# Second layer's feed-forward: matrices loaded into the attention's rooms, first rows normalised in its tail, work split by halves of features

## The chip, the cores and the metric

The kernel runs on one core of one Trainium2 chip. The metric is the device time of one execution in microseconds (us), the lower the better. It is compared by the median of several runs.

## The reference, cut to what matters

Two layers act on x, 4 sequences of 1024 tokens with 256 features. The first is a recurrent mixer with a gated feed-forward. The second, in which the change lies, is an attention block with its own feed-forward, and then a mixture of experts. The changed step is the feed-forward inside the second layer's attention block:

```python
conn = skip + src2                       # src2: differential attention, projected by Wo, plus bo
h2 = _layernorm(conn, ln2_g, ln2_b)
src3 = jax.nn.relu(h2 @ W1.T + b1) @ W2.T + b2
return conn + src3
```

W1 is 1024 x 256 and W2 is 256 x 1024, all in fp32.

## The kernel before, in words

PE, DVE (VectorE), ACT (ScalarE), POOL (GpSimd) and SP each run a list of instructions in program order and wait for one another with semaphores. The program is a row of blocks; a block ends with a barrier of all engines, so the last engine to finish sets the start of the next block. The second layer runs `attention` (L946) and `mlp` (L1487) for each of two halves h of the tokens: attention(0), mlp(0), attention(1), mlp(1), each one block, and then `moe`. A half has 16 tiles of 128 tokens, four from each of four batches b. c.H1 holds the half's running sum.

Attention goes through 16 rounds of eight positions. In a round SP spreads K into Kbd (L1068), PE makes the scores (L1299), DVE and ACT and POOL turn them into probabilities in T, POOL's `normalize` (L1116) writes them out, and POOL and ACT spread V into Vbd. Kbd, Vbd and T belong to the attention's own memory and are given back at its end. After the rounds comes a tail: PE transposes the results, DVE and ACT normalise them (L1468 to L1473), and PE multiplies them by Wo (L1372) in two groups of four products, PR[0] and PR[1]. DVE adds each product to H1 (L1480); these eight additions are the last work of the block. Before each product PE waits in `bank_free` (L1241) until the bank used six jobs earlier has been emptied.

`mlp` works in split arithmetic: an fp32 operand is held as a rounded high part (written by ACT) and a low part (the difference, written by DVE in the helper `low_part`, L52), and `product3` (L45 to L47) adds three products. Its block opens with SP loading w1, w2 and b2 (L1528 to L1530). DVE's `look` (L1652, L1656) takes mean and variance of a batch's four tiles, POOL makes the reciprocal root (L1547, L1549), DVE's `normalize` writes xhat (L1664), PE's `turn` transposes it (L1601), and ACT's `by_feature` (L1562) scales it into the high part of hT and into h_in, for each of two halves k of the features. DVE's `h_split` takes hT's low part in one instruction over both halves. ACT's casts L1577 and L1580 make the high parts of w1 and w2, DVE their low parts. Then PE runs 32 steps (four batches, eight blocks m of the 1024 inner features): `up` makes f1 (it waits for `h_low` at m = 0), ACT's `bend` (L1572, L1573) applies the relu, DVE's `r_split` takes the low part, and two steps later `down` adds to f2, which opens each batch with b2's row (L1621). `turn`, `by_feature`, `look`, `h_split` and `normalize` of the next batches are placed by hand between these steps. At the start DVE's order is: look(0), look(1), normalize(0), low part of w1, h_split(0), normalize(1), low part of w2 and of b2's rows, and then the steps.

Of the kernel before, what the change touches and what calls it, by code (L numbers as in the profile page):

```python
# [15 lines left out]
P = 128  # L16
# [5 lines left out]
TH = B * TJ  # L22
# [922 lines left out]

def attention(c, h, own):  # L946
# [33 lines left out]
    Kbd = c.sb("Kbd", [P, 2, 4, G8, NH], ctx=own)  # L980
    Vbd = c.sb("Vbd", [P, 2, TH, P], ctx=own)
    T = c.sb("T", [P, 3, 4 * G8, NH], ctx=own)
# [38 lines left out]
    dve_order, pool_order, tail_order = sem("dve_order"), sem("pool_order"), sem("tail_order")  # L1021

# [13 lines left out]
    with nc.Block() as block:  # L1036
# [26 lines left out]
        def _(sp):  # L1063
# [11 lines left out]
            for i in range(2, GB):  # L1075
                sp.wait_ge(s_ready, upto(i - 2))
                spread_k(i, i % 2)

        @block.gpsimd
        def _(pool):  # L1080
# [8 lines left out]
            for n in range(8):  # L1089
                rstd(n)  # L1090
                if n == 1:
                    order.did(pool.memset(top[:], FMAX))
                    pool.memset(Kbd[:], 0.0).then_inc(blank, 1)
# [38 lines left out]
            for i in range(GB + 1):  # L1132
# [349 lines left out]


FF = 1024


def mlp(c, h, own):  # L1487
# [10 lines left out]
    stats = c.sb("stats", [P, 2, TJ, 6], ctx=own)
    mv = c.sb("mv", [P, 2, TJ, 2], ctx=own)
    ve = c.sb("ve", [P, TJ], ctx=own)  # L1500
    rs = c.sb("rs", [P, 2, TJ], ctx=own)
    xhat = c.sb("xhat", [P, 2, TJ, DM], ctx=own)
    h_in = c.sb("h_in", [P, 2, KD, TJ * P], ctx=own)
# [7 lines left out]
    w1_loaded, w2_loaded, stats_ready, rstd_ready, xhat_ready = sem("w1_loaded"), sem("w2_loaded"), sem("stats"), sem("rstd"), sem("xhat")  # L1511
# [814 lines left out]
```

## Time and profile before

| what | us |
|---|---|
| median of three runs (1339.1, 1339.77, 1345.51) | 1339.77 |
| the profiled execution | 1340.57 |
| its span, first to last instruction | 1338.6 |
| PE busy | 1074.4 |
| DVE busy | 825.8 |
| ACT busy | 648.3 |
| POOL busy | 382.1 |

All times in rows are counted from the start of the span. An instruction's row gives its start, its duration, the engine, the line in the kernel, the operation, what it writes and reads, and in square brackets how long the engine had been idle before it and what ended the wait. "x4" means that four like instructions are merged into the row. The helper's line L52 stands for every low part, whatever it is for; the names tell which: `ml_w` is w1 or w2, `ml_hT` the normalised rows, `ml_rT` the relu's output, `l_H` H1. The page's chain of waits that ended last starts at 1154.7 us, in the mixture of experts.

### The profile page before, as it was taken

The numbers are of one execution on the slowest core, as the hardware profiler recorded it, in microseconds if no ns is written. First come the engines' busy times: TensorE is split into PE (matmuls) and PEld (weight loads), VectorE is DVE, ScalarE is ACT, GpSimd is POOL, SyncE is SP. The second block draws the span as 40 slices with busy tenths as digits, with TensorE's granted clock in tenths as the row PEclk, the third lists the DMA queues.
The fourth block names the chain that finished last, engine by engine and source line by source line (L and its number), as shares of the span: only waits on it lengthen the run. The fifth ranks groups of instructions, "written<-read, shape, count | busy, mean of one in ns | idle before, by whom it ended". The sixth has DMA issues, their size and how long they took to land. (4 is left out here: it accounts for less than half of the span.)

```text
span 1338.6 us, 23715 instructions
## 1 busy us (share of the span) xinstructions
PE 1074.4 (80%) x9343; PEld 887.3 (66%) x9344; DVE 825.8 (62%) x1468; ACT 648.3 (48%) x1094; POOL 382.1 (29%) x319
## 2 busy tenths in 40 slices
PE   6969996997965778756999577775689957599996
PEld 5658886997962466645898247664579857366664
DVE  6786645657468559955554855995555475344443
ACT  6555514425323447862563244787265345333332
POOL 1000002013033339940000332995000030144442
PEclk9989997998987888997899788899889955699999
DMA  8040002000000000002000000000100098534431
GB/s 272 1 133 1 1 0 98 2 1 1 1 1 0 0 21 27 23 2 67 0 1 1 1 0 17 28 26 2 63 6 1 1 335 288 171 110 123 123 125 34
DMA packets 45659, 70.50 MB, mean 53 GB/s; under 512 B 5666, under 2 KB 37171, under 8 KB 45301
## 3 DMA queue, kind: packets, MB, share of 16 engines
q1 hardware_dynamic: 39224, 45.39, 10.1%
q0 software_dynamic: 4992, 19.54, 4.7%
q10 hardware_dynamic: 1344, 4.19, 0.8%
q8 instruction: 70, 1.15, 0.4%
q14 instruction: 29, 0.23, 0.1%
HBM read 48.10 MB, written 17.73 MB: 49 GB/s over the span
## 5 line engine op out<-in xcount | busy, mean ns | idle before, releaser
L1151 ACT COPY at_area<-at_work 128x512 f32<-128x512 f32 (+1 forms) x136 | 91.1, 708 | 94.8 <-PE at_work L1259 40.2
L52 DVE TENSOR_TENSOR ml_rT<-ml_r_in,ml_rT 128x512 fp32r<-128x512 f32 x64 | 44.2, 690 | 89.7 <-ACT ml_r_in L1573 89.5
L1572 ACT ACTIVATE ml_rT<-ml_f,cols 128x512 fp32r<-128x512 f32 x64 | 44.3, 692 | 85.2 <-PE ml_f L47 85.2
L2183 PEld LDWEIGHTS moe_dn<-moe_w,moe_aT 128*128 128x128 f32 x312 | 59.3, 190 | 25.1 <-issue 19.1
L2164 PE MATMUL moe_up<-moe_w,moe_hsT 128*128 x156 | 74.7, 602 | 0.4 <-issue 0.4
L2183 PE MATMUL moe_dn<-moe_w,moe_aT 128*128 x312 | 73.8, 380 | 0.8 <-ACT moe_aT L2206 0.8
L1299 PE MATMUL at_work<-at_Kbd,at_area 32*32 32x128 f32 x2048 | 49.7, 303 | 29.4 <-DVE at_T L1436 27.1
L1259 PE MATMUL at_work<-w_qk,at_area 128*128 128x512 f32 x128 | 64.6, 663 | 9.6 <-ACT at_area L1147 9.6
L45 PE MATMUL ml_f<-ml_w,ml_rT 128*128 128x256 f32 x256 | 71.8, 281 | 0.0
L46 PE MATMUL ml_f<-ml_w,ml_rT 128*128 128x256 f32 x256 | 71.2, 278 | 0.0
L47 PE MATMUL ml_f<-ml_w,ml_rT 128*128 128x256 f32 x256 | 71.1, 278 | 0.0
L1299 PEld LDWEIGHTS at_work<-at_Kbd,at_area 32*32 32x32 f32 x2048 | 39.9, 113 | 38.5 <-issue 35.0
L1108 POOL TENSOR_TENSOR at_T<-at_mx,at_T 128x1024 f32<-128x1024 f32 x32 | 61.2, 1911 | 11.2 <-DVE at_mx L1442 11.2
L2132 POOL DMA_INDIRECT out<-moe_ys,moe_token_out x39 | 39.3, 1009 | 87.2 <-DVE moe_ys L2243 87.2
L45 PE MATMUL ffn_gp<-ffn_hT,ffn_w 128*128 128x256 f32 x192 | 56.3, 293 | 9.9 <-DVE ffn_hT L52 9.9
L1116 POOL TENSOR_TENSOR at_area<-at_T,at_Z 128x1024 f32<-128x1024 f32 x32 | 61.2, 1911 | 0.7 <-DVE at_Z L1451 0.7
L2202 ACT ACTIVATE moe_a<-moe_a 128x512 f32<-128x512 f32 x39 | 24.6, 630 | 75.6 <-DVE moe_a L2228 75.6
L1125 POOL TENSOR_TENSOR at_Vbd<-at_area,maskV 128x1024 f32<-128x1024 f32 x32 | 60.4, 1891 | 2.3 <-PE at_work L1333 2.3
L2228 DVE TENSOR_TENSOR moe_a<-moe_up,moe_b 128x512 f32<-128x512 f32 x39 | 27.0, 692 | 55.2 <-PE moe_up L2164 55.2
L695 ACT ACTIVATE ffn_G<-ffn_gp,cols 128x256 f32<-128x256 f32 x72 | 30.2, 470 | 62.5 <-PE ffn_gp L47 62.5
L45 PE MATMUL ml_f<-ml_hT,ml_w 128*128 128x512 f32 x128 | 52.0, 406 | 8.4 <-DVE ml_hT L52 8.4
L1259 PEld LDWEIGHTS at_work<-w_qk,at_area 128*128 128x128 f32 x128 | 26.6, 214 | 43.5 <-issue 29.0
(321 smaller groups left out, 3347.5 us busy)
## 6 DMA issues: line engine op xcount, KB each, us to landing
moe_w<-in_moe_w SPq DMA_DIRECT2D x16, 512.0 KB, 10.6
row_dram<-X SPq DMA_DIRECT2D x16, 512.0 KB, 5.1
at_Kbd<-at_area SPq DMA_DIRECT2D x128, 32.0 KB, 1.8
ml_w_in<-in_w SPq DMA_DIRECT2D x4, 1024.0 KB, 6.3
row_dram<-moe_hrow SPq DMA_DIRECT2D x8, 512.0 KB, 7.7
X<-in_x SPq DMA_DIRECT2D x6, 512.0 KB, 9.6
rows<-mod_rows_dram SPq DMA_DIRECT2D x1, 3072.0 KB, 11.4
w_ffn<-in_w_ffn SPq DMA_DIRECT2D x1, 2048.0 KB, 15.8
```

The source lines that it names most:

```text
L45: pe.matmul(out, lhs[0], rhs[0], start=start, stop=False)
L46: pe.matmul(out, lhs[0], rhs[1], start=False, stop=False)
L47: return pe.matmul(out, lhs[1], rhs[0], start=False, stop=stop)
L1108: pool.tensor_tensor(T[:, i % 3], mx[:, i % 2].unsqueeze(2).broadcast_to([P, 4 * G8, NH]), T[:, i % 3], ALU.subtract).then_inc(t_ready, 1)
L1116: pool.tensor_tensor(PN[:, i % 2].rearrange("p k n a -> p n k a"), T[:, i % 3].rearrange("p n (k a) -> p n k a", k=2), Z[:, i % 2].unsquee ...
L1125: pool.tensor_tensor(Vbd[:, s].rearrange("p t (G d) -> p t G d", d=DV)[:, :, BY_ACT:, :], VT[:, i, :, :].unsqueeze(2).broadcast_to([P, TH, ...
L1151: return act.copy(out, in_)
L1259: last = pe.matmul(work[:, n % 6, :], tok[:, k, t, b, :], c.w_qk[:, k, :], start=(k == 0), stop=(k == KD - 1))
L1299: last = pe.matmul(SC[NH * j:NH * (j + 1), q, g2 * P:(g2 + 1) * P], QT[rows, i * G8 + g, :], Kbd[rows, s, :, g, :], start=True, stop=True)
L1572: act.activation(rT[:, n % RING, 0, :], f1[:, n % 2, :], ACT.Relu, bias=c.cols[:, col:col + 1])
L2164: last = pe.matmul(up[:, j % 2, :], hsT[:, j % 2, k, :], w1[:, bass.ds(e, 1), k, :], start=(k == 0), stop=(k == KD - 1))
L2183: last = pe.matmul(dn[:, j % 2, 0:DM], aT[:, j % 2, m, :], w2[:, bass.ds(e, 1), m, :], start=(m == 0), stop=(m == HM // P - 1))
```

## The change

Kbd, Vbd and T become views of three rooms that live through the whole second layer. In the tail of the attention w1 is loaded into Kbd's room once the last scores are made, and w2 and b2 into T's room once the last probabilities are written. DVE looks at batches 0 and 1 and normalises batch 0 between its two groups of additions, with POOL's root behind POOL's last round. In `mlp` the loads and this work fall away; xhat and h_in are views of Vbd's room. `h_split` takes each half of the features by itself, and `up` waits for each half by itself. Some semaphore counts follow from this. Declarations and repeated replacements are cut.

```diff
@@ -943,6 +943,27 @@
     dve.tensor_scalar(c.combine[:, 1, :], c.combine[:, 1, :], c.lam[:, 0:1], None, ALU.mult)
 
 
+FF = 1024
+
+
+def feed_forward_room(c):
+
+
+    c.k_room = c.sb("k_room", [P, KD * FF], ctx=c.layer1)
+    c.v_room = c.sb("v_room", [P, 2, KD * FF], ctx=c.layer1)
+    c.t_room = c.sb("t_room", [P, 3 * 1024], ctx=c.layer1)
+    MF = FF // P
+    c.w1_in = c.k_room[:].rearrange("p (k n) -> p k n", k=KD)
+    c.w2_in = c.t_room[:, 0:MF * DM].rearrange("p (m n) -> p m n", m=MF)
+    c.b2 = c.t_room[:, MF * DM:MF * DM + DM]
+    c.ff_stats = c.sb("ff_stats", [P, 2, TJ, 6], ctx=c.layer1)
+    c.ff_mv = c.sb("ff_mv", [P, 2, TJ, 2], ctx=c.layer1)
+    c.ff_ve = c.sb("ff_ve", [P, TJ], ctx=c.layer1)
+    c.ff_rs = c.sb("ff_rs", [P, 2, TJ], ctx=c.layer1)
+    c.ff_xhat = c.v_room[:, 0].rearrange("p (s t n) -> p s t n", s=2, t=TJ)
+    c.ff_h_in = c.v_room[:, 1].rearrange("p (s k n) -> p s k n", s=2, k=KD)
+
+
 def attention(c, h, own):
 
 
@@ -977,9 +998,9 @@
...
-    Kbd = c.sb("Kbd", [P, 2, 4, G8, NH], ctx=own)
-    Vbd = c.sb("Vbd", [P, 2, TH, P], ctx=own)
-    T = c.sb("T", [P, 3, 4 * G8, NH], ctx=own)
+    Kbd = c.k_room[:].rearrange("p (s t g n) -> p s t g n", s=2, t=4, g=G8)
+    Vbd = c.v_room[:].rearrange("p s (t n) -> p s t n", t=TH)
+    T = c.t_room[:].rearrange("p (s r n) -> p s r n", s=3, n=NH)
...
@@ -1075,6 +1099,13 @@
             for i in range(2, GB):
                 sp.wait_ge(s_ready, upto(i - 2))
                 spread_k(i, i % 2)
+            sp.wait_ge(s_ready, upto(GB - 1))
+            sp.dma_start(c.w1_in, c.d["w1"].rearrange("(k p) n -> p k n", p=P)).then_inc(w1_loaded, 16)
+            sp.wait_ge(norm_ready, upto(GB - 1))
+            sp.dma_start(c.w2_in, c.d["w2"].rearrange("(k p) n -> p k n", p=P)).then_inc(w2_loaded, 16)
+            sp.dma_start(c.b2, c.d["rows"][ROW["b2_attn"]:ROW["b2_attn"] + 1, :].broadcast_to([P, DM])).then_inc(w2_loaded, 16)
+            sp.wait_ge(w1_loaded, h * 16 + 16)
+            sp.wait_ge(w2_loaded, h * 32 + 32)
 
         @block.gpsimd
         def _(pool):
...
@@ -1136,6 +1167,14 @@
                     normalize(i - 1)
                 if 2 <= i < GB:
                     spread_v(i, i % 2)
+
+            for b in range(2):
+                pool.wait_ge(ff_stats_ready, h * 2 + b + 1)
+                if b:
+                    pool.wait_ge(ff_rstd_ready, h * 2 + b)
+                pool.tensor_scalar(c.ff_ve[:], c.ff_mv[:, b, :, 1], EPS, None, ALU.add).then_inc(ff_order, 1)
+                pool.wait_ge(ff_order, h * 2 + b + 1)
+                pool.tensor_tensor(c.ff_rs[:, b], c.ff_ve[:], c.mhalf[:, 0:TJ], ALU.pow).then_inc(ff_rstd_ready, 1)
 
         @block.scalar
         def _(act):
@@ -1479,9 +1518,21 @@
                     dve.wait_ge(full, h * JOBS + n + 1)
                     dve.tensor_tensor(c.H1[:, m:m + 2, :], c.H1[:, m:m + 2, :],
                                       work[:, n % 6, :].rearrange("p (q n) -> p q n", q=2), ALU.add).then_inc(empty_d, 1)
-
-
-FF = 1024
+                if u == 0:
+                    emptied_wait(dve, PR[0][3], h)
+                    for b in range(2):
+                        for t in range(TJ):
+                            last = dve.bn_stats(c.ff_stats[:, b, t, :], c.H1[:, b * TJ + t, :])
+                        last.then_inc(ff_looked, 1)
+                        dve.wait_ge(ff_looked, h * 2 + b + 1)
+                        for t in range(TJ):
+                            last = dve.bn_aggr(c.ff_mv[:, b, t, :], c.ff_stats[:, b, t, :])
+                        last.then_inc(ff_stats_ready, 1)
+                    dve.wait_ge(ff_rstd_ready, h * 2 + 1)
+                    dve.wait_ge(pv_ready, upto(GB - 1))
+                    for t in range(TJ):
+                        dve.tensor_scalar(c.ff_xhat[:, 0, t, :], c.H1[:, t, :], c.ff_mv[:, 0, t, 0:1],
+                                          c.ff_rs[:, 0, t:t + 1], ALU.subtract, ALU.mult)
 
 
 def mlp(c, h, own):
@@ -1492,15 +1543,10 @@
 
     w1 = c.sb("w1", [P, 2, KD, FF], F32R, ctx=own)
     w2 = c.sb("w2", [P, 2, MF, DM], F32R, ctx=own)
-    w1_in, w2_in = c.sb("w1_in", [P, KD, FF], ctx=own), c.sb("w2_in", [P, MF, DM], ctx=own)
-    b2, b2_row = c.sb("b2", [P, DM], ctx=own), c.sb("b2_row", [P, 2, DM], F32R, ctx=own)
+    w1_in, w2_in, b2 = c.w1_in, c.w2_in, c.b2
+    b2_row = c.sb("b2_row", [P, 2, DM], F32R, ctx=own)
     pick_in, pick = c.sb("pick_in", [P, P], ctx=own), c.sb("pick", [P, P], F32R, ctx=own)
...
+    stats, mv, ve, rs, xhat, h_in = c.ff_stats, c.ff_mv, c.ff_ve, c.ff_rs, c.ff_xhat, c.ff_h_in
...
@@ -1522,12 +1568,6 @@
         return h * STEPS + n + 1
 
     with nc.Block() as block:
-
-        @block.sync
-        def _(sp):
-            sp.dma_start(w1_in[:], d["w1"].rearrange("(k p) n -> p k n", p=P)).then_inc(w1_loaded, 16)
-            sp.dma_start(w2_in[:], d["w2"].rearrange("(k p) n -> p k n", p=P)).then_inc(w2_loaded, 16)
-            sp.dma_start(b2[:], d["rows"][ROW["b2_attn"]:ROW["b2_attn"] + 1, :].broadcast_to([P, DM])).then_inc(w2_loaded, 16)
 
         @block.gpsimd
         def _(pool):
@@ -1538,14 +1578,12 @@
             pool.memset(pick_in[64:65, :], 1.0).then_inc(pick_clear, 1)
             pool.wait_ge(pick_clear, 3 * h + 3)
 
-            for b in range(B):
-                pool.wait_ge(stats_ready, h * B + b + 1)
-                if b:
-                    pool.wait_ge(rstd_ready, h * B + b)
-                if b >= 2:
-                    pool.wait_ge(xhat_ready, h * B + b - 1)
+            for b in range(2, B):
+                pool.wait_ge(stats_ready, h * 2 + b - 1)
+                if b > 2:
+                    pool.wait_ge(rstd_ready, h * 2 + b - 2)
...
@@ -1554,7 +1592,7 @@
             def by_feature(b):
                 if b >= 2:
                     act.wait_ge(f1_ready, nth((b - 1) * MF - 1))
-                    act.wait_ge(h_low, h * B + b - 1)
+                    act.wait_ge(h_low, h * 2 * B + 2 * (b - 1))
                 for k in range(KD):
                     act.wait_ge(tp_ready, h * 2 * B + 2 * b + k + 1)
                     g, o = COL["ln2_g"] + k, COL["ln2_b"] + k
@@ -1573,13 +1611,11 @@
                 act.activation(r_in[:, n % RING, :], f1[:, n % 2, :], ACT.Relu,
                                bias=c.cols[:, col:col + 1]).then_inc(rT_ready, 1)
 
-            act.wait_ge(w1_loaded, h * 16 + 16)
-            act.copy(w1[:, 0], w1_in[:]).then_inc(w1_high, 1)
+            act.copy(w1[:, 0], w1_in).then_inc(w1_high, 1)
             by_feature(0)
-            act.wait_ge(w2_loaded, h * 32 + 32)
-            act.copy(w2[:, 0], w2_in[:]).then_inc(w2_high, 1)
+            act.copy(w2[:, 0], w2_in).then_inc(w2_high, 1)
             for q in range(2):
-                last = act.copy(b2_row[:, q, :], b2[:])
+                last = act.copy(b2_row[:, q, :], b2)
             last.then_inc(b2_high, 1)
             act.wait_ge(pick_clear, 3 * h + 3)
             act.copy(pick[:], pick_in[:]).then_inc(pick_ready, 1)
@@ -1593,8 +1629,8 @@
         def _(pe):
 
             def turn(b):
-                pe.wait_ge(xhat_ready, h * B + b + 1)
                 if b:
+                    pe.wait_ge(xhat_ready, h * 3 + b)
                     pe.wait_ge(hT_ready, h * 2 * B + 2 * b)
                 for k in range(KD):
                     for t in range(TJ):
@@ -1603,11 +1639,11 @@
 
             def up(b, m):
                 n = b * MF + m
-                if m == 0:
-                    pe.wait_ge(h_low, h * B + b + 1)
                 if n >= 2:
                     pe.wait_ge(rT_ready, nth(n - 2))
                 for k in range(KD):
+                    if m == 0:
+                        pe.wait_ge(h_low, h * 2 * B + 2 * b + k + 1)
                     last = product3(pe, f1[:, n % 2, :], [w1[:, i, k, m * P:(m + 1) * P] for i in range(2)],
                                     [hT[:, b % 2, i, k, :] for i in range(2)], start=(k == 0), stop=(k == KD - 1))
                 last.then_inc(f1_ready, 1)
@@ -1646,19 +1682,17 @@
         def _(dve):
 
             def look(b):
-                if b >= 2:
-                    dve.wait_ge(xhat_ready, h * B + b - 1)
                 for t in range(TJ):
                     last = dve.bn_stats(stats[:, b % 2, t, :], c.H1[:, b * TJ + t, :])
                 last.then_inc(dve_order, 1)
-                dve.wait_ge(dve_order, h * B + b + 1)
+                dve.wait_ge(dve_order, h * 2 + b - 1)
                 for t in range(TJ):
                     last = dve.bn_aggr(mv[:, b % 2, t, :], stats[:, b % 2, t, :])
                 last.then_inc(stats_ready, 1)
 
             def normalize(b):
-                dve.wait_ge(rstd_ready, h * B + b + 1)
                 if b >= 2:
+                    dve.wait_ge(rstd_ready, h * 2 + b - 1)
                     dve.wait_ge(tp_ready, h * 2 * B + 2 * (b - 1))
                 for t in range(TJ):
                     last = dve.tensor_scalar(xhat[:, b % 2, t, :], c.H1[:, b * TJ + t, :], mv[:, b % 2, t, 0:1],
@@ -1666,8 +1700,9 @@
                 last.then_inc(xhat_ready, 1)
 
             def h_split(b):
-                dve.wait_ge(hT_ready, h * 2 * B + 2 * b + 2)
-                low_part(dve, hT[:, b % 2, 1], h_in[:, b % 2], hT[:, b % 2, 0]).then_inc(h_low, 1)
+                for k in range(KD):
+                    dve.wait_ge(hT_ready, h * 2 * B + 2 * b + k + 1)
+                    low_part(dve, hT[:, b % 2, 1, k], h_in[:, b % 2, k], hT[:, b % 2, 0, k]).then_inc(h_low, 1)
 
             def r_split(b, m):
                 n = b * MF + m
@@ -1686,15 +1721,12 @@
                 dve.wait_ge(sum_order, h * 2 * B + i + 1)
                 dve.tensor_tensor(xs, xs, y, ALU.add)
 
-            look(0)
-            look(1)
-            normalize(0)
+            normalize(1)
             dve.wait_ge(w1_high, h + 1)
-            low_part(dve, w1[:, 1], w1_in[:], w1[:, 0]).then_inc(w1_low, 1)
+            low_part(dve, w1[:, 1], w1_in, w1[:, 0]).then_inc(w1_low, 1)
             h_split(0)
-            normalize(1)
             dve.wait_ge(w2_high, h + 1)
-            low_part(dve, w2[:, 1], w2_in[:], w2[:, 0]).then_inc(w2_low, 1)
+            low_part(dve, w2[:, 1], w2_in, w2[:, 0]).then_inc(w2_low, 1)
             dve.wait_ge(b2_high, h + 1)
             for q in range(2):
                 last = low_part(dve, b2_row[64:P, q, :], b2[64:P], b2_row[64:P, q, :])
@@ -2263,6 +2295,7 @@
         c.layer0.close()
         c.phase = "l1_"
         c.H1 = c.sb("H1", [P, TH, DM], ctx=c.layer1)
+        feed_forward_room(c)
         for h in range(HALVES):
             with ExitStack() as own:
                 attention(c, h, own)
```

## Rows read from the trace of the kernel before

**Rows 1.** First line of the page: the span of the profiled execution.
```profile
span 1338.6 us, 23715 instructions
```

**Rows 2.** Timeline of PE, first half: start us, us, instruction [idle before <- releaser].
```profile
632.14 1.97 PE L1601 MATMUL ml_tp<-ident,ml_xhat 128*128 128x128 f32 x8 [5.88 <-DVE ml_xhat L1664]
638.36 0.77 PE L45 MATMUL ml_f<-ml_hT,ml_w 128*128 128x512 f32 x1 [4.24 <-DVE ml_hT L52]
...
645.62 0.63 PE L1621 MATMUL ml_f<-ml_b_row,ml_pick 128*128 128x512 f32 x2
```

**Rows 3.** Timeline of DVE, first half, attention's tail to the feed-forward.
```profile
616.45 0.69 DVE L1480 TENSOR_TENSOR l_H<-l_H,at_work 128x512 f32<-128x512 f32 x1 [1.04 <-PE at_work L1372]
621.12 0.69 DVE L1480 TENSOR_TENSOR l_H<-l_H,at_work 128x512 f32<-128x512 f32 x1 [3.98 <-PE at_work L1372]
...
626.30 0.69 DVE L1480 TENSOR_TENSOR l_H<-l_H,at_work 128x512 f32<-128x512 f32 x1 [1.04 <-PE at_work L1372]
627.31 1.40 DVE L1652 BATCH_NORM_STATS2 ml_stats<-l_H 128x6 f32<-128x256 f32 x4 [0.32 <-PEq L1036]
...
630.74 1.35 DVE L1664 TENSOR_SCALAR ml_xhat<-l_H,ml_mv,ml_rs 128x256 f32<-128x256 f32 x4
634.30 2.29 DVE L52 TENSOR_TENSOR ml_w<-ml_w_in,ml_w 128x2048 fp32r<-128x2048 f32 x1 [2.21 <-ACT ml_w L1577]
636.99 1.22 DVE L52 TENSOR_TENSOR ml_hT<-ml_h_in,ml_hT 128x1024 fp32r<-128x1024 f32 x1 [0.39 <-ACT ml_h_in L1562]
...
641.74 0.76 DVE L52 TENSOR_TENSOR ml_b_row<-ml_b,ml_b_row 64x256 fp32r<-64x256 f32 x2
```

**Rows 4.** Timelines of DVE and PE, second half, one row of each.
```profile
963.38 1.41 DVE L1652 BATCH_NORM_STATS2 ml_stats<-l_H 128x6 f32<-128x256 f32 x4 [0.32 <-PEq L1036]
...
974.32 0.77 PE L45 MATMUL ml_f<-ml_hT,ml_w 128*128 128x512 f32 x1 [4.12 <-DVE ml_hT L52]
```

**Rows 5.** Stretches: length; busy us (instructions) of PE, PEld, DVE, ACT, POOL; PEclk, DMA, GB/s.
```profile
638.00:735.00 97.00, 95.09 (x608) 86.06 (x608) 49.13 (x88) 49.72 (x80) 4.87 (x4) 0.97 0.00 1
```

**Rows 6.** Timeline of SP's queue, first half.
```profile
549.68 11.60 SPq L1068 DMA_DIRECT2D at_Kbd<-at_area  x9
627.27 0.39 SPq L1528 DMA_DIRECT2D ml_w_in<-in_w  x1
```

**Rows 7.** View of the tile ml_w_in: its four loads.
```profile
DMA to landing us min/median/max: 5.0/6.3/7.6
```

**Rows 8.** Timeline of ACT, first half.
```profile
632.37 1.90 ACT L1577 CAST ml_w<-ml_w_in 128x2048 fp32r<-128x2048 f32 x1 [13.34 <-DMA ml_w_in<-in_w]
634.18 0.77 ACT L1562 ACTIVATE ml_hT<-ml_tp,cols 128x512 fp32r<-128x512 f32 x1
...
636.84 1.91 ACT L1580 CAST ml_w<-ml_w_in 128x2048 fp32r<-128x2048 f32 x1
```

**Rows 9.** Timeline of POOL, first half.
```profile
583.09 1.91 POOL L1116 TENSOR_TENSOR at_area<-at_T,at_Z 128x1024 f32<-128x1024 f32 x1 [0.17 <-DVE at_Z L1451]
...
629.60 1.04 POOL L1549 TENSOR_TENSOR ml_rs<-ml_ve,mhalf 128x4 f32<-128x4 f32 x1
...
657.33 1.86 POOL L1549 TENSOR_TENSOR ml_rs<-ml_ve,mhalf 128x4 f32<-128x4 f32 x1
```

**Rows 10.** Stretches of two us: the granted clock is PEclk, 1.00 being 2.4 GHz.
```profile
628.00:630.00 2.00, 0.00 (x0) 0.00 (x0) 1.97 (x10) 0.00 (x0) 0.63 (x2) 0.86 0.74 195
642.00:644.00 2.00, 2.00 (x11) 1.67 (x10) 1.19 (x3) 0.98 (x2) 0.00 (x0) 0.73 0.00 0
976.00:978.00 2.00, 2.00 (x7) 1.53 (x7) 1.97 (x2) 0.75 (x2) 0.00 (x0) 0.60 0.00 0
```

**Rows 11.** Timelines of ACT's queue and DVE where the experts' block starts.
```profile
1073.27 0.36 ACTq L1870 DMA_DIRECT2D moe_b<-in_moe_b  x1
...
1073.31 1.41 DVE L1972 BATCH_NORM_STATS2 moe_stats<-X 128x6 f32<-128x256 f32 x4 [0.30 <-PEq L1524]
```

**Rows 12.** Timeline of PE in the last rounds of the first half.
```profile
566.79 0.45 PE L1312 MATMUL at_tp<-combine,at_area 128*64 128x64 f32 x6 [1.35 <-issue]
```

More of the change, by code:

```diff
@@ L1021, in attention @@
     dve_order, pool_order, tail_order = sem("dve_order"), sem("pool_order"), sem("tail_order")
+    w1_loaded, w2_loaded = sem("w1_loaded"), sem("w2_loaded")
+    ff_looked, ff_stats_ready, ff_rstd_ready = sem("ff_looked"), sem("ff_stats_ready"), sem("ff_rstd_ready")
+    ff_order = sem("ff_order")
     def emptied_by(n, hh):
@@ L1092, in _ @@
                     order.did(pool.memset(top[:], FMAX))
-                    pool.memset(Kbd[:], 0.0).then_inc(blank, 1)
+                    pool.memset(Kbd, 0.0).then_inc(blank, 1)
             for b in range(B):
@@ L1494, in mlp @@
     w2 = c.sb("w2", [P, 2, MF, DM], F32R, ctx=own)
-    w1_in, w2_in = c.sb("w1_in", [P, KD, FF], ctx=own), c.sb("w2_in", [P, MF, DM], ctx=own)
-    b2, b2_row = c.sb("b2", [P, DM], ctx=own), c.sb("b2_row", [P, 2, DM], F32R, ctx=own)
+    w1_in, w2_in, b2 = c.w1_in, c.w2_in, c.b2
+    b2_row = c.sb("b2_row", [P, 2, DM], F32R, ctx=own)
     pick_in, pick = c.sb("pick_in", [P, P], ctx=own), c.sb("pick", [P, P], F32R, ctx=own)
[L1498 to L1503, printed above, removed]
+    stats, mv, ve, rs, xhat, h_in = c.ff_stats, c.ff_mv, c.ff_ve, c.ff_rs, c.ff_xhat, c.ff_h_in
     hT = c.sb("hT", [P, 2, 2, KD, TJ * P], F32R, ctx=own)
@@ L1510, in mlp @@
     sem = lambda n: c.shared("mlp_" + n)
-    w1_loaded, w2_loaded, stats_ready, rstd_ready, xhat_ready = sem("w1_loaded"), sem("w2_loaded"), sem("stats"), sem("rstd"), sem("xhat")
+    stats_ready, rstd_ready, xhat_ready = sem("stats"), sem("rstd"), sem("xhat")
     tp_ready, hT_ready, f1_ready, rT_ready = sem("tp"), sem("hT"), sem("f1"), sem("rT")
@@ L1539, in _ @@
             pool.wait_ge(pick_clear, 3 * h + 3)
-            for b in range(B):
-                pool.wait_ge(stats_ready, h * B + b + 1)
-                if b:
-                    pool.wait_ge(rstd_ready, h * B + b)
-                if b >= 2:
-                    pool.wait_ge(xhat_ready, h * B + b - 1)
+            for b in range(2, B):
+                pool.wait_ge(stats_ready, h * 2 + b - 1)
+                if b > 2:
+                    pool.wait_ge(rstd_ready, h * 2 + b - 2)
                 pool.tensor_scalar(ve[:], mv[:, b % 2, :, 1], EPS, None, ALU.add).then_inc(pool_order, 1)
-                pool.wait_ge(pool_order, h * B + b + 1)
+                pool.wait_ge(pool_order, h * 2 + b - 1)
                 pool.tensor_tensor(rs[:, b % 2], ve[:], c.mhalf[:, 0:TJ], ALU.pow).then_inc(rstd_ready, 1)
```

## The prediction

> **What bounds the kernel now.** I read the page's first line for the span [rows 1], then, since the chain that ended last reaches back only into the mixture of experts and says nothing of the stretch that is changed, the timelines of the engines around the step from attention to feed-forward. In the first half the last addition of the attention runs from 626.30 to 626.99 and the next block starts at 627.3; the first "up" product of the feed-forward starts at 638.36 [rows 2, 3]. These 11.4 us are almost empty on PE: one group of eight transposes, 1.97 us, and otherwise two waits, 5.88 us for DVE's xhat and 4.24 us for DVE's low part of hT. The second half repeats it: block start 963.4, first up 974.32 [rows 4]. Behind the first up PE is busy almost without a break, 95.1 of the 97 us from 638 to 735 [rows 5], so what the first up gains the whole stage gains, and the next block starts that much sooner.
>
> Two chains run side by side in the gap and end nearly together. One is the load: the w1 load is issued at 627.27 and lands 5.0 us later [rows 6, 7], then ACT's cast starts at 632.37 [rows 8]. The other is DVE: two looks (statistics) from 627.31 to 630.74, then 1.35 us of normalising, and PE's transposes at 632.14. After that all is serial: cast 1.90, four by-feature activations, 634.18 to 636.9, DVE's low part of w1, 2.29, and of hT, 1.22, which ends at 638.21 [rows 3, 8]. Removing one chain alone would leave the other: the change has to remove both, and does.
>
> **The change, part by part, first half.**
>
> *Loads.* They move to SP's queue behind the last wait on scores (w1) and on the last normalised probabilities (w2, b2). SP's last K spread is issued by 561.3 and nothing follows until 627.27 [rows 6], so no DMA stands behind them. The later of the two conditions is POOL's L1116, ending at 585.0 [rows 9]; with the slowest landing of 7.6 us [rows 7] all is there by 593, 34 us before the block ends. SP's two waits for landing are then free. Cost nothing; the cover is the 42 us of tail.
>
> *Rows normalised in the tail.* DVE gets, behind the fourth addition of the first group (ends 617.14), two looks, 3.43 us, one normalising, 1.35, and three short waits [rows 3]: it is done at about 622.0, while the next addition could start at 621.12. That one starts some 0.9 us late, and at 0.69 each the four have caught up before the last, which PE releases only at 626.30. PE does not wait for these banks: the products of the second group use banks that were emptied earlier. On POOL the root of the variance comes behind its last round; it has been idle since 585.0. In the feed-forward it took 1.04 us, and was ready 0.1 us before DVE asked [rows 3, 9]; elsewhere, beside DVE's two-input work, 1.86. Even that moves the first addition by under 1 us more. Cost nothing.
>
> *The new start.* ACT's cast starts with the block, 627.3, and ends at 629.2. Meanwhile PE transposes (1 to 2 us) and DVE normalises the second batch, 1.35, to 628.7. By-feature runs from 629.1; the four take 2.7 us, so the first feature half is there at 630.5 and the second at 631.9. DVE splits w1 from 629.25 to 631.55: now this ends last, not the activations. Then comes the hT split by halves: 0.69 (an addition of two 128x512 operands [rows 3]) in place of 1.22, which ends at 632.2, and PE follows 0.15 us later, as it did at 638.21. First up at 632.3: **6.0 us** earlier. Of this the split by halves carries about 0.9: whole, it could start only at 631.9 and would end at 633.1.
>
> *Later in the stage.* w2's cast now ends at 633.8, its split (2.29 like w1's) at 636.1; the b2 rows, 0.76, and the first r split, 0.69, end at 637.6 [rows 3]. PE comes to its first "down" 7.3 us after the first up [rows 2], at 639.6: 2.0 us of slack. The later hT splits cost DVE 2 x 0.69 for 1.22, three times a half, beside PE's steady work: nothing. The waits dropped from look and POOL were met already: nothing.
>
> *Second half.* The same 5.0 us from block start to first up gives 968.4 for 974.32: **6.0 us** [rows 4].
>
> *Clock.* The granted clock fell to 1.2 GHz in the gap: 0.86 over 628 to 630 puts the fall at 629.4, 3.2 us after the last product; 0.73 over 642 to 644 puts the rise back to 2.4 GHz at 643.1, 4.7 us after the first up. In the second half the rise is at 977.6, 3.3 us after [rows 10]. So some 8 us of ups run at half the clock, which costs 4.0 us. After the change PE is idle for about 1 us, transposes, and idle for 4 us. Bounds: none of the ups at the low clock (a gain of 4.0, since 2.4 + 1.6), or both halves as long as the longer (a loss of 0.7). I take no change, as the remaining gap of 4 us is longer than the 3.2 us after which it fell.
>
> *Sum.* 6.0 + 6.0 = 12.0 us. The profiled execution took 1340.57 us (span 1338.6), 0.8 above the median of the runs, 1339.77. It goes to 1328.6, and the median to **1327.8**.
>
> *A cost that no row of this place shows: code.* ACT and PE now act with the first instruction of the new block, where they used to wait 5 us. At another block's start ACT's first issue came at 1073.27, just ahead of DVE's first instruction, 0.30 us after its last of the block before [rows 11]: no delay, and I take none. The other end is PE's longest stall in the late rounds for which no releaser is shown, 1.35 us [rows 12]; on ACT it would cost 1.35 in each half, 2.7 in all. The Trainium skill (Runtime: NRT & Kernel Launch, Instruction fetch mechanics) says that a taken branch to a page of code outside the current window forces a fetch before execution goes on. By that rule, if the step into the block is such a branch, the cast would start late and the sum would be nearer 9; the row at 1073 speaks against it.
>
> **Rivals.**
> *Clock kept.* PE's eight transposes now lie in the middle of the gap. If they keep the clock at 2.4 GHz, another 4.0 us go: 1323.8. For it: in the first half the idle time ahead of the ups shrinks from 12 us with 2 us of work to 5 with 1 to 2. Against: the fall after 3.2 us. Chance 0.14.
>
> *Late code.* ACT's first cast 1.35 us late in each half: 1327.8 + 2.7 = 1330.5. Chance 0.13.
>
> *A wait in the tail takes the place of the one removed.* DVE's wait for POOL's root now stands ahead of the four last additions, on which the block's end hangs. With POOL late by L they end at 617.14 + 4.8 + 4 x 0.69 + L = 624.7 + L, against 626.99. So it decides from L = 2.3; every further us costs one in each half; the gain is gone at L = 8.3, and at L = 12 the time is 1327.8 + 2 x 9.7 = 1347.2, slower than before. For it: only that the wait is new in this queue. Against: POOL is idle there, and its slowest root is 0.8 us above its fastest [rows 9]. Chance 0.04.
>
> *The loads cost the rounds what they save.* The change would then only move them: four large loads of 6.3 us [rows 7]; if the last rounds ran at half pace under them, 4 x 6.3 x 0.5 = 12.6 come back: 1340.4. Against: DVE normalised in 1.35 us under the very load [rows 3], and the last rounds wait for nothing that DMA brings. Chance 0.07.
>
> **How the numbers follow.** Forecast 0.62, the rivals 0.38. The first three cases are faster by more than 0.5% (6.7 us, below 1333.1; about what a measurement of this kernel can tell from no change): 0.89, less 0.01 for the forecast's own error. Same 0.08, slower 0.04. The range takes in the clock kept, 1323.8, and late code with the clock's loss, 1330.5 + 0.7, and some 1 to 2 us on each side, because the profiled execution and the median differ by 0.8 and a shift of 6 us moves where the clock falls and rises in all that follows: 1322.5 to 1333.
>
> **What would show it.** Right: w1's load issued long before the block's end; the ACT cast within 0.4 us of the block's start; DVE's w1 split ending last before the first up; block start to first up 5.0 us in both halves; the last addition of the attention still 0.3 us ahead of the block. Wrong: a first addition of the second group so late that the last one follows it without a pause; a cast that starts over 1 us into the block; a first "down" that waits for the w2 split; rounds longer by microseconds; or ups at the half clock for much longer than 4.7 us.

## The result, and the profile after

The median went from 1342.13 us (20 runs, 1337.06 to 1346.53) to **1336.9 us** (20 runs, 1331.51 to 1340.85), both on the same chip: a ratio of 0.9956, with a 95% interval of 0.9943 to 0.997. By this ratio 5.9 us are gained, between 4.0 and 7.6, where 12.0 were forecast; the medians alone differ by 5.2. Against 1327.8 the time is 9.1 us high, outside the range up to 1333; 2.4 of these are the start, 1342.13 here where the forecast began at 1339.77. The profiled execution shows:

First line of the page, the kernel after:

```profile
span 1335.6 us, 23727 instructions
```

Timeline of all engines around the step from attention to feed-forward, first half, the kernel after (start us, us, instruction, idle before it and its releaser):

```profile
630.85 0.69 DVE L1519 TENSOR_TENSOR l_H<-l_H,at_work 128x512 f32<-128x512 f32 x1 [1.04 <-PE at_work L1411]
...
631.84 1.91 ACT L1614 CAST ml_w<-l_k_room 128x2048 fp32r<-128x2048 f32 x1 [8.25 <-PEq L1060]
631.86 1.07 PE L1637 MATMUL ml_tp<-ident,l_v_room 128*128 128x128 f32 x8 [1.05 <-PEq L1060]
631.87 1.38 DVE L1698 TENSOR_SCALAR l_v_room<-l_H,l_ff_mv,l_ff_rs 128x256 f32<-128x256 f32 x4 [0.33 <-PEq L1060]
...
633.77 2.29 DVE L52 TENSOR_TENSOR ml_w<-l_k_room,ml_w 128x2048 fp32r<-128x2048 f32 x1 [0.53 <-ACT ml_w L1614]
...
635.98 1.29 DVE L52 TENSOR_TENSOR ml_hT<-l_v_room,ml_hT 128x512 fp32r<-128x512 f32 x2
...
636.82 0.77 PE L45 MATMUL ml_f<-ml_hT,ml_w 128*128 128x512 f32 x1 [3.89 <-DVE ml_hT L52]
```

The block starts at 631.8. ACT, PE and DVE all begin with it: the cast that waited 13.34 us in [rows 8] now has only the barrier before it. DVE's low part of w1 ends at 636.06, and behind it lie the low parts of hT's two halves of the features; it is the last thing that the first of these waits for. The first up starts at 636.82, **5.0 us** after the block's start against 11.1 in [rows 2, 3]. In the second half the row is

```profile
967.62 0.77 PE L45 MATMUL ml_f<-ml_hT,ml_w 128*128 128x512 f32 x1 [3.88 <-DVE ml_hT L52]
```

also 5.0 us after its block's start (962.63), for [rows 4]. The tail that pays for it, timelines of DVE, POOL and SP in the kernel after:

```profile
621.00 0.69 DVE L1519 TENSOR_TENSOR l_H<-l_H,at_work 128x512 f32<-128x512 f32 x1 [1.04 <-PE at_work L1411]
...
625.16 1.35 DVE L1534 TENSOR_SCALAR l_v_room<-l_H,l_ff_mv,l_ff_rs 128x256 f32<-128x256 f32 x4
626.43 0.68 DVE L1519 TENSOR_TENSOR l_H<-l_H,at_work 128x512 f32<-128x512 f32 x1
627.40 0.69 DVE L1519 TENSOR_TENSOR l_H<-l_H,at_work 128x512 f32<-128x512 f32 x1 [0.29 <-PE at_work L1411]
629.13 0.69 DVE L1519 TENSOR_TENSOR l_H<-l_H,at_work 128x512 f32<-128x512 f32 x1 [1.04 <-PE at_work L1411]
```

```profile
623.94 1.04 POOL L1177 TENSOR_TENSOR l_ff_rs<-l_ff_ve,mhalf 128x4 f32<-128x4 f32 x1
```

```profile
575.83 0.39 SPq L1103 DMA_DIRECT2D l_k_room<-in_w  x1
590.76 0.37 SPq L1105 DMA_DIRECT2D l_t_room<-in_w  x1
```

The first addition of the second group runs directly behind the normalising, 626.43; from the next on DVE waits for PE again, as before. The loads are issued 56 and 41 us ahead of the block. So the gap shrank by 6.1 and 6.0 us. To see where half of this went, the profile is cut into stages (us): "gap" is block start to first up, "rest" first up to the next block's start, "step" the median time from one up and down to the next.

| profile | gap, rest: half 1 | gap, rest: half 2 | step |
|---|---|---|---|
| before | 11.09, 99.62 | 10.97, 98.99 | 2.76 |
| after | 5.00, 102.34 | 4.99, 100.87 | 2.82 |
| after, places restored | 4.98, 100.16 | 4.98, 98.88 | 2.76 |
| after, clock held | 4.99, 97.46 | 4.99, 97.45 | 2.76 |

The first two rows: 12.1 us gained in the gaps, 4.6 lost in the rest, where PE is busy almost without a break. The other stages are no witness for a few us: the first layer, whose code is the same, ends between 400.0 and 406.7 in the profiles of this study (400.5 before, 406.1 after). In the pair above this hides most of the gain in the span, and it is why the experiments are compared by stage first. Between single runs a difference of a few us therefore ranks nothing.

The loss is in every step. View of the tile rT, 660 to 720 us (duration ns min/median/max), the kernel before:

```profile
L46 PEld LDWEIGHTS ml_f<-ml_w,ml_rT x84: 187/188/193, 659.9 to 719.2; 128*128 128x128 f32 x84
L46 PE MATMUL ml_f<-ml_w,ml_rT x84: 275/277/282, 660.0 to 719.3; 128*128 128x256 f32 x84
```

and the kernel after:

```profile
L46 PE MATMUL ml_f<-ml_w,ml_rT x82: 281/283/283, 659.8 to 719.7; 128*128 128x256 f32 x82
...
L46 PEld LDWEIGHTS ml_f<-ml_w,ml_rT x82: 187/192/192, 660.1 to 720.0; 128*128 128x128 f32 x82
```

The same product of the same shape takes 283 ns for 277, its weight load 192 for 188, at the full clock in both. By their starts, the twelve products of a down take 1.432 us for 1.386, the six of an up 1.388 for 1.374 (medians). 32 steps x 0.06 = 1.9 us in each half. Timeline of PE, the first and the sixth product of a down, the up behind it and the next down, the kernel before:

```profile
701.14 0.28 PE L45 MATMUL ml_f<-ml_w,ml_rT 128*128 128x256 f32 x1
...
701.73 0.28 PE L47 MATMUL ml_f<-ml_w,ml_rT 128*128 128x256 f32 x1
...
702.52 0.39 PE L45 MATMUL ml_f<-ml_hT,ml_w 128*128 128x512 f32 x1
...
703.90 0.28 PE L45 MATMUL ml_f<-ml_w,ml_rT 128*128 128x256 f32 x1
```

and the kernel after:

```profile
701.51 0.28 PE L45 MATMUL ml_f<-ml_w,ml_rT 128*128 128x256 f32 x1
...
702.10 0.28 PE L47 MATMUL ml_f<-ml_w,ml_rT 128*128 128x256 f32 x1
...
702.94 0.40 PE L45 MATMUL ml_f<-ml_hT,ml_w 128*128 128x512 f32 x1
...
704.33 0.28 PE L45 MATMUL ml_f<-ml_w,ml_rT 128*128 128x256 f32 x1
```

The first five products of a down take 0.59 us in both. The last seven take 0.79 before and 0.84 after, 113 and 120 ns from start to start: all that a down loses is lost there.

A smaller part is the clock. Stretches of two us, the kernel after (PEclk is the last column but two, 1.00 is 2.4 GHz):

```profile
628.00:630.00 2.00, 2.00 (x11) 1.75 (x10) 0.78 (x2) 0.00 (x0) 0.00 (x0) 1.00 0.00 0
...
636.00:638.00 2.00, 1.19 (x3) 1.02 (x4) 1.27 (x3) 2.00 (x2) 0.00 (x0) 0.54 0.00 0
...
642.00:644.00 2.00, 2.00 (x12) 1.84 (x11) 0.44 (x2) 1.26 (x2) 0.00 (x0) 0.75 0.00 0
...
970.00:972.00 2.00, 2.00 (x10) 1.56 (x9) 1.97 (x3) 1.27 (x2) 0.00 (x0) 0.83 0.00 0
```

0.75 over 642 to 644 puts the rise at 643.0, 6.2 us after the first up; before it came after 4.7 [rows 10]. That costs (6.2 - 4.7) / 2 = 0.75 us here, an estimate. In the second half 0.83 over 970 to 972 puts it at 970.7, 3.1 us after the first up for 3.3, which gives 0.1 back.

### The profile page after: what moved, and what is told of

It reads as the page before. It is cut to its first block and busy times, and to the rows that moved or that the text cites. A ratio compares the mean times of both kernels' runs of the same rounds, so it can differ in the third digit from the quotient of the medians.

```text
span 1335.6 us, 23727 instructions
## 1 busy us (share of the span) xinstructions
PE 1079.7 (81%) x9343; PEld 890.1 (67%) x9344; DVE 826.8 (62%) x1476; ACT 648.9 (49%) x1094; POOL 380.2 (28%) x319
## 5 line engine op out<-in xcount | busy, mean ns | idle before, releaser
L1338 PE MATMUL at_work<-l_k_room,at_area 32*32 32x128 f32 x2048 | 48.1, 294 | 31.1 <-DVE l_t_room L1475 28.8
L45 PE MATMUL ml_f<-ml_w,ml_rT 128*128 128x256 f32 x256 | 72.5, 283 | 0.0
L47 PE MATMUL ml_f<-ml_w,ml_rT 128*128 128x256 f32 x256 | 72.4, 283 | 0.0
L46 PE MATMUL ml_f<-ml_w,ml_rT 128*128 128x256 f32 x256 | 72.4, 283 | 0.0
L1338 PEld LDWEIGHTS at_work<-l_k_room,at_area 32*32 32x32 f32 x2048 | 38.8, 110 | 39.7 <-issue 36.4
L1139 POOL TENSOR_TENSOR l_t_room<-at_mx,l_t_room 128x1024 f32<-128x1024 f32 x32 | 61.5, 1922 | 10.4 <-DVE at_mx L1481 10.4
L1147 POOL TENSOR_TENSOR at_area<-l_t_room,at_Z 128x1024 f32<-128x1024 f32 x32 | 61.5, 1923 | 1.6 <-DVE at_Z L1490 1.6
L1156 POOL TENSOR_TENSOR l_v_room<-at_area,maskV 128x1024 f32<-128x1024 f32 x32 | 60.8, 1903 | 1.7 <-PE at_work L1372 1.7
```

Source lines behind the costliest of these rows:

```text
L45: pe.matmul(out, lhs[0], rhs[0], start=start, stop=False)
L46: pe.matmul(out, lhs[0], rhs[1], start=False, stop=False)
L47: return pe.matmul(out, lhs[1], rhs[0], start=False, stop=stop)
L1139: pool.tensor_tensor(T[:, i % 3], mx[:, i % 2].unsqueeze(2).broadcast_to([P, 4 * G8, NH]), T[:, i % 3], ALU.subtract).then_inc(t_ready, 1)
L1147: pool.tensor_tensor(PN[:, i % 2].rearrange("p k n a -> p n k a"), T[:, i % 3].rearrange("p n (k a) -> p n k a", k=2), Z[:, i % 2].unsquee ...
L1156: pool.tensor_tensor(Vbd[:, s].rearrange("p t (G d) -> p t G d", d=DV)[:, :, BY_ACT:, :], VT[:, i, :, :].unsqueeze(2).broadcast_to([P, TH, ...
```

## The experiments

The theory from this profile: the change frees places in the feed-forward's memory, so its remaining tiles start elsewhere, and products are slower where their operands' starts stand in a certain way to each other. What moved, as the remainder of the start by 512 bytes in each partition: w1 and w2 from 224 to 32, while hT, r_in and rT stay at 32. So the distance, hT less w (and rT less w), goes from 320 to 0. The rival: the split by halves and the views in the rooms cost the steps, by DVE's added instructions or by reads of the same rooms. Padding tiles that nobody reads tell them apart.

**Places restored.** In the kernel after:

```diff
+    c.sb("pad_w", [P, 48], ctx=own)
     w1 = c.sb("w1", [P, 2, KD, FF], F32R, ctx=own)
...
+    c.sb("pad_h", [P, 80], ctx=own)
     hT = c.sb("hT", [P, 2, 2, KD, TJ * P], F32R, ctx=own)
```

> The changed kernel with 192 bytes of padding before the feed-forward's w1 and 320 before hT, so that the addresses of w1, w2, hT, r_in and rT have the same remainders by 512 as in the kernel before (224 for w1 and w2, 32 for hT, r_in and rT; in the changed kernel all are 32). Theory A (the operands' places in the memory set the pace of PE's products): an up-and-down step of the feed-forward takes 2.76 us as in the kernel before, not the 2.82 of the changed one, each half of it is 1.7 to 2.0 us shorter, and the ratio to the kernel before falls from 0.9956 to about 0.9928. Theory B (the pace comes from the new order of work or from the chip it ran on): 2.82 stays and so does 0.9956.

Measured: the step is 2.76 again, third row of the table; 1332.78 us for 1340.35, ratio 0.9932 (0.9908 to 0.9955), 9.1 us by the ratio. The tile rT in this kernel:

```profile
L46 PEld LDWEIGHTS ml_f<-ml_w,ml_rT x83: 187/188/192, 660.9 to 719.8; 128*128 128x128 f32 x83
L46 PE MATMUL ml_f<-ml_w,ml_rT x83: 276/276/281, 661.0 to 719.9; 128*128 128x256 f32 x83
```

Every instruction of the change is still there, and the loss is gone. The rival falls.

**The places of the kernel after, in the kernel before** (320 bytes ahead of w1, 192 ahead of hT, so that both start at 32):

```diff
+    c.sb("pad_w", [P, 80], ctx=own)
     w1 = c.sb("w1", [P, 2, KD, FF], F32R, ctx=own)
...
+    c.sb("pad_h", [P, 48], ctx=own)
     hT = c.sb("hT", [P, 2, 2, KD, TJ * P], F32R, ctx=own)
```

> The kernel before with padding that puts w1, w2, hT, r_in and rT all at remainder 32, as in the changed kernel, and nothing else changed. Theory A: its step rises from 2.76 to 2.82 us, and the kernel is 3.4 to 4 us slower than the kernel before, ratio 1.0025 to 1.003. Theory B: 2.76 and ratio 1.000.

Measured: ratio 1.0049 (1.0029 to 1.0069), step 2.82, gaps 11.09 and 11.01 as before, rests 101.62 and 101.18, so 2.0 and 2.2 us longer. The loss needs nothing of the change but the places. These 4.2 us make a ratio of about 1.003, the top of what was expected and inside the interval; the rest of 1.0049 does not show in these stages and is not explained.

**Which places.** Two more on the kernel after: 192 bytes ahead of w1 alone, so that w and hT are both at 224,

```diff
+    c.sb("pad_w", [P, 48], ctx=own)
     w1 = c.sb("w1", [P, 2, KD, FF], F32R, ctx=own)
```

> The changed kernel with only the 192 bytes before w1: all five operands move together, to remainder 224. Theory A in the form that the operands' places against one another count: a step stays at 2.82 us. Theory A in the form that each operand's own place counts: 2.76, or between, by whether w1 and w2 or hT and rT matter. Theory B: 2.82.

and 192 bytes ahead of hT alone, so that hT less w is 192.

```diff
+    c.sb("pad_h", [P, 48], ctx=own)
     hT = c.sb("hT", [P, 2, 2, KD, TJ * P], F32R, ctx=own)
```

> The changed kernel with 192 bytes before hT alone: w1 and w2 at remainder 32, hT, r_in and rT at 224, the kernel before's distance turned round. If places against one another count, a step takes 2.76 us; if each operand's own place counts, it stays at 2.82. Theory B: 2.82.

Measured: 2.82 at 1330.71 us and 2.81 at 1333.79 (one run each). The first shows that at a distance of 0 the place makes no difference. The second missed: any distance but 0 was to be good, and at 192 a step is as long, made up otherwise, a down 1.41 and an up 1.40. So three more, of one run each: rT alone moved by 320 bytes; w at 0 and hT at 320, that is the good distance on a round address; and w at 224 with a distance of 256.

```diff
+    c.sb("pad_r", [P, 80], ctx=own)
     rT = c.sb("rT", [P, RING, 2, TJ * P], F32R, ctx=own)
```

> The changed kernel with 320 bytes before rT alone: rT at remainder 352, so 320 above w2's as in the kernel before; w1, w2, hT and r_in stay at 32. The profiles so far put most of the loss in the twelve products of a down (1.43 us against 1.38), which read rT and w2, and little in the six of an up (1.39 against 1.38), which read w1 and hT. If rT's place against w2's is what counts, a down takes 1.38 us again and a step 2.77. If hT against w1 counts as well or instead, the step stays between 2.79 and 2.82.

```diff
+    c.sb("pad_w", [P, 120], ctx=own)
     w1 = c.sb("w1", [P, 2, KD, FF], F32R, ctx=own)
...
+    c.sb("pad_h", [P, 80], ctx=own)
     hT = c.sb("hT", [P, 2, 2, KD, TJ * P], F32R, ctx=own)
```

> The changed kernel with w1 and w2 at remainder 0 and hT, r_in and rT at 320: the same distances as in the kernel before, but every tile begins on a multiple of 64 bytes, where all of them lay 32 bytes past one. If only the distance counts, a step takes 2.76 us; if the boundary counts too, it differs from 2.76 by 0.02 or more, down to 2.70.

```diff
+    c.sb("pad_w", [P, 48], ctx=own)
     w1 = c.sb("w1", [P, 2, KD, FF], F32R, ctx=own)
...
+    c.sb("pad_h", [P, 64], ctx=own)
     hT = c.sb("hT", [P, 2, 2, KD, TJ * P], F32R, ctx=own)
```

> The changed kernel with w1 and w2 at remainder 224 and hT, r_in and rT at 480, a distance of 256 in place of 320 (fast, 2.76), 0 (slow, 2.82) and 192 (slow, 2.81). If the distances above 192 are all good, a step takes 2.76 us; if 320 is one good place among bad ones, 2.80 to 2.82.

Measured steps: 2.80 (a down 1.41), 2.76 and 2.82; times 1333.73, 1332.58 and 1331.74 beside 1340.57 of the kernel before. A distance of 256 is as bad as 0, and the good one, 320, is 64 more than 256; it is as good with w at 0 as at 224. But with rT alone at 320 a down gets back only 0.02 of its 0.05: all its products take 118 ns. What the other 0.03 hangs on is not shown. That kernel differs from the good ones in hT's distance, in that of r_in from rT, and in w2's own place, 32; a kernel with w2 at 32 and the rest at 320 was not run.

**PE alone.** Is it PE's two reads, weights and moving rows, or another engine's? Behind the last down of each half of the kernel after, PE repeats products of the down kind with its weights read z columns (4z bytes) further on, while the other engines rest; then products of the up kind, 24 a burst. One burst, with z = 16:

```diff
+            for i in range(4):
+                for t in range(3):
+                    z = 16 + t * P
+                    pe.matmul(f1[:, 0, 0:DM], rT[:, i % RING, 0, z:z + P], w2[:, 0, i % MF, :], start=True, stop=True)
+                    pe.matmul(f1[:, 0, 0:DM], rT[:, i % RING, 0, z:z + P], w2[:, 1, i % MF, :], start=True, stop=True)
+                    pe.matmul(f1[:, 0, 0:DM], rT[:, i % RING, 1, z:z + P], w2[:, 0, i % MF, :], start=True, stop=True)
```

> Added work only: behind the last down of each half PE repeats products of the down kind (weights from rT, 256 moving columns from w2) into a bank that nobody reads any more, in bursts of 36 with the weights read from a start shifted by 0, 64, 128, 192, 256 and again 0 bytes, and then products of the up kind (weights from w1, 512 columns from hT) in bursts of 24 shifted by 0, 64, 128 and 192 bytes. A cover of 72 runs first, in which DVE ends its additions; the bursts run with the other engines at rest. Theory A (PE's own two reads, weights and moving rows, disturb each other when their starts are at the same remainder): the burst at shift 0 takes 36 x 0.119 = 4.29 us, that at 64 bytes 36 x 0.115 = 4.14, that at 256 again 4.29. Theory B (the delay needs the other engines' reads and writes of the same rooms at the same time): all bursts of a kind take the same, 4.14 or less. The whole execution is longer than the kernel after by about 2 x 50 us under both.

Timeline of PE, the first product of each burst of 36, distances 0, 64, 128, 192, 256 and 0 bytes, and of the first burst of ups:

```profile
736.91 0.28 PE L1689 MATMUL ml_f<-ml_w,ml_rT 128*128 128x256 f32 x1
...
741.23 0.28 PE L1695 MATMUL ml_f<-ml_w,ml_rT 128*128 128x256 f32 x1
...
745.47 0.28 PE L1701 MATMUL ml_f<-ml_w,ml_rT 128*128 128x256 f32 x1
...
749.75 0.28 PE L1707 MATMUL ml_f<-ml_w,ml_rT 128*128 128x256 f32 x1
...
753.99 0.28 PE L1713 MATMUL ml_f<-ml_w,ml_rT 128*128 128x256 f32 x1
...
758.31 0.28 PE L1719 MATMUL ml_f<-ml_w,ml_rT 128*128 128x256 f32 x1
...
762.63 0.40 PE L1725 MATMUL ml_f<-ml_hT,ml_w 128*128 128x512 f32 x1
```

From start to start the bursts take 4.32, 4.24, 4.28, 4.24, 4.32 and 4.32 us, in the second half within 0.01 of that. PE alone is slowest at 0 and again at 256, 120 ns a product, which is the pace of the kernel after: the slow pace needs no other engine. But the gain is half of what was expected: 0.08 for 36 products is 0.027 for the twelve of a down, of 0.05 lost in the kernel, and about what moving rT alone gave back, 0.02. At best a burst's product takes 118 ns, as with rT alone moved, and never 113. The bursts differ from a down in more than the resting engines: they write one bank again and again, and w2 stays at 32.

The ups go another way: 5.47, 5.60 and 5.57 us, quickest at 0. Here the weights, w1, are shifted, so that hT less w is 0, 192 and 128 by the remainder of 256; at the last shift it is 64, and the starts of the burst are 229 ns apart. At 64 and 192 this is the pace of an up in the kernels (229 and 233 ns a product, 1.374 and 1.400 us an up), but at 0 PE alone takes 228 and the kernel after 231: the 0.014 that an up loses does not come with the other engines at rest.

**The parts of the change, one undone at a time**, on the kernel with the places restored. First the loads, put back to the block's start:

```diff
-            sp.dma_start(c.w1_in, c.d["w1"].rearrange("(k p) n -> p k n", p=P)).then_inc(w1_loaded, 16)
...
+        @block.sync
+        def _(sp):
+            sp.dma_start(w1_in, d["w1"].rearrange("(k p) n -> p k n", p=P)).then_inc(w1_loaded, 16)
...
+            act.wait_ge(w1_loaded, h * 16 + 16)
             act.copy(w1[:, 0], w1_in).then_inc(w1_high, 1)
```

> The padded changed kernel with one part undone: w1, w2 and b2 are loaded at the start of the feed-forward's block again. My theory (two chains that end together, so either one alone keeps most of the gap): w1 lands 5.1 us into the block, cast to 7.0, DVE's w1 split to 9.3, the first half of hT's to 10.0, first up 10.1 us after the block's start in both halves, against 5.0 with all parts and 11.0 before. Rival (each part gives its own share, about 3 us): 8.0.

Then the looks, POOL's roots and the normalising of batch 0, put back into the feed-forward:

```diff
+            look(0)
+            look(1)
+            normalize(0)
             dve.wait_ge(w1_high, h + 1)
...
             h_split(0)
+            normalize(1)
```

> The padded changed kernel with one part undone: both looks and the first normalising are in the feed-forward's block again. My theory: xhat at 4.8 us, PE's transposes behind it, the first half of the features at 7.3, first up 7.7 to 8.2 us after the block's start, by the clock of the transposes. Rival (the load was the one that bound): 5.0 to 6.0.

Then the hT split, in one instruction:

```diff
-                for k in range(KD):
-                    dve.wait_ge(hT_ready, h * 2 * B + 2 * b + k + 1)
-                    low_part(dve, hT[:, b % 2, 1, k], h_in[:, b % 2, k], hT[:, b % 2, 0, k]).then_inc(h_low, 1)
+                dve.wait_ge(hT_ready, h * 2 * B + 2 * b + 2)
+                low_part(dve, hT[:, b % 2, 1], h_in[:, b % 2], hT[:, b % 2, 0]).then_inc(h_low, 1)
```

> The padded changed kernel with hT's low part taken in one instruction over both halves of the features, as before. My theory: it starts when the last by-feature activation ends, 4.6 us into the block, takes 1.22, and the first up is at 5.9 to 6.0 us, against 5.0 with halves. Rival (the w1 split still ends last and hides it): 5.5, the longer split alone.

Measured, one run each: gaps of 9.95 and 9.98, of 8.35 and 8.35 (0.15 above the expected range), of 6.00 and 6.00, where all three parts give 4.98; times 1340.72, 1338.52 and 1333.12 beside 1341.12 of the kernel before. In the first, ACT is the witness:

```profile
633.61 1.90 ACT L1617 CAST ml_w<-l_k_room 128x2048 fp32r<-128x2048 f32 x1 [13.21 <-DMA l_k_room<-in_w]
```

and in the second PE, which waits for the normalised rows as in [rows 2]:

```profile
635.42 1.97 PE L1617 MATMUL ml_tp<-ident,l_v_room 128*128 128x128 f32 x8 [5.89 <-DVE l_v_room L1678]
```

Without the loads' part 1.1 of the 6.1 us remain, without the normalising's 2.7, without the halves 5.1 (first half). So undoing them costs 5.0, 3.4 and 1.0 us, 9.4 together for a gain of 6.1: the loads and the normalising lie in chains side by side, and each hides part of what the other gives.

**Clock held.** 26 transposes of the identity, whose result nobody reads, fill PE's wait for w1's low part; the places are restored too.

```diff
             turn(0)
+            for i in range(26):
+                pe.transpose(f1[:, 1, 0:P], c.ident[:], c.ident[:])
             pe.wait_ge(w1_low, h + 1)
```

> The padded changed kernel with 26 more transposes of the identity on PE, behind the first group of transposes, into a bank that the second up overwrites: they fill the gap of 3.9 us and change no result. If the low clock of the first ups is a cost of the gap, the clock stays at 2.4 GHz, the first two ups take 1.4 us each where they took 2.7, the first up still starts 5.0 us into the block, and the stretch from the first up to the block's end falls from 100.2 and 98.9 us to 97 to 98 in both halves; ratio to the kernel before 0.990 to 0.991. If the wait for w2's split or the relu's parts takes over, the stretch falls by under 1 us.

Measured: 1327.2 us (1323.91 to 1329.82) for 1341.12, ratio **0.9889** (0.9864 to 0.9915), faster than both kernels; it was compared by runs with the kernel before alone, and the interval overlaps that of the places restored without the transposes (0.9908 to 0.9955), so what the transposes add is read from the stages. Timeline of PE in it:

```profile
630.50 3.00 PE L1670 MATMUL ml_f<-ident 128*128 128x128 f32 x26
634.55 0.47 PE L45 MATMUL ml_f<-ml_hT,ml_w 128*128 128x512 f32 x1 [1.05 <-DVE ml_hT L52]
634.85 0.40 PE L46 MATMUL ml_f<-ml_hT,ml_w 128*128 128x512 f32 x1
```

Stretches, same columns as above:

```profile
631.00:634.00 3.00, 2.50 (x23) 2.26 (x21) 2.49 (x2) 3.00 (x5) 0.00 (x0) 1.00 0.00 0
634.00:636.00 2.00, 1.45 (x6) 1.24 (x7) 1.02 (x3) 2.00 (x3) 0.00 (x0) 1.00 0.00 0
636.00:638.00 2.00, 2.00 (x13) 1.69 (x12) 2.00 (x1) 2.00 (x6) 0.00 (x0) 1.00 0.00 0
```

The idle time ahead of the first up falls to 1.05 us, the clock stays at 1.00, and the gap itself does not grow (4.99). The rests lose 2.7 and 1.4 us against the kernel with the places restored.

## Why the prediction was right or wrong

*Loads*: right. Issued 56 and 41 us ahead, no wait for them is left. *Rows normalised in the tail*: right, to the detail that the first addition runs late and the last one still waits 1.04 us for PE. The rival of a tail wait did not come: POOL's root took 1.04 us, as in [rows 9]. *New start*: right. The terms stand in the rows: the low part of hT's first half of the features waits last for w1's split, 2.29; 5.0 us forecast, 5.00 and 4.99 measured. The sentence that the split "ends last, not the activations" holds for this half alone: the second half's activations end at 636.42, after the split's 636.06, as the prediction's own times (631.9 and 631.55) had it, and hold nothing up. The halves were given 0.9 and carry 1.0.

*Later in the stage* failed, and with it the sentence that "what the first up gains the whole stage gains". It priced what the change does to the stage by its instructions (w2's split in time, which held: PE comes to the first down without a wait; the later hT splits "beside PE's steady work: nothing", which held too) and left out that moving tiles out of the block's memory moves those that stay. The term that it lacked is 32 steps x 0.06 = 1.9 us in each half, 3.8 of the 12.0. Restoring the places gives it back (step 2.76), and putting the same places into the kernel before takes it there (2.82).

*Clock*: "no change" was near, in part by luck: a loss of 0.75 in the first half, a gain of 0.1 in the second, together inside the bounds given. But the bound of a loss took the longer rise, 4.7 us, as the longest, and 6.2 came in the first half. Eight transposes in the middle of the gap did not hold the clock; 26 more did, and were worth 4.1 us in the two halves, where 4.0 had been worked out for this rival. So the sum by the runs is -12.1 + 3.8 + 0.6 = -7.7, where the stages of the profiled pair give -7.5 and the ratio of the runs 5.9 (4.0 to 7.6). The 1.6 us between the stages and the ratio are not traced: blocks whose code is the same differ by more than that from profile to profile, the experts' block by 3.2 (265.3 us before, 267.1 after, up to 268.5).

*Late code* did not come: ACT's cast starts 0.02 us after the block's first instruction and 0.30 after the tail's last addition, as DVE did before (0.32, [rows 3]). The Trainium skill (Runtime: NRT & Kernel Launch, Instruction fetch mechanics) says that a taken branch to code outside the current window forces a fetch before execution goes on; no such delay shows in these rows. *The loads cost the rounds* did not come either: the attention blocks took 225.7 and 223.5 us after and 226.8 and 225.4 before.

Left open: why a distance of 64 by the remainder of 256 is good in the whole step, and 0 and 192 are not. With the other engines at rest PE shows the slow pace of a down, 120 ns, and about half of its loss, 120 against 118. What lets the last seven products of a down run at 113 where all distances are 320, and what slows the ups at 0, is not shown.

## What to carry to other kernels

When tiles leave a scope, the ones that stay move: compare the starts of what feeds TensorE before and after, by their remainders, and compare the duration of one unchanged product in both profiles, before looking for the loss among the changed instructions. Where two chains run side by side, what one is worth alone says little of what both are worth. A wait of TensorE that can't be removed can be filled with products that nobody reads, if the rows behind it ran at the lower clock; here that gave 4.1 us by the stages.

## What the runs showed of the hardware

A product's time depends on where its two operands start. With the other engines at rest, 36 products of 256 columns took 4.32 us where weights and moving rows had the same remainder by 256 bytes, 4.28 at 128 bytes more and 4.24 at 64 or 192. It is no one rule for all shapes: 24 products of 512 columns were quickest at 0, 5.47 us against 5.57 and 5.60. The Trainium skill (SBUF — State Buffer, Who interferes with whom) says that TensorE reads moving rows and weights through two independent ports and never waits on anyone. The times here, 4.32 and 4.24, differ by 2% with nothing else running, by the distance of its own two reads, and the measurement decides.

The clock's rise can come later with less idle time before it: 6.2 us after the first up with a gap of 5.0 us, 4.7 with one of 11.1 (3.1 and 3.3 in the second half). And transposes of the identity hold the full clock as real products do: 1.00 in every stretch, where the same place showed 0.54.
